# Diagonal keys by four masked copies on ScalarE, and the smallest upper blocks summed on GpSimd

### Which function is being tuned?

```python
smask = (np.bitwise_and(i[:, None], i[None, :]) == 0)
def layer(h, p):
    q, k, v = (h @ w + b for each of wq, wk, wv)          # 16 heads of 8
    scores = jnp.einsum('bhqd,bhkd->bhqk', q, k) * scale
    scores = scores * smask
    a = jax.nn.softmax(scores, axis=-1)
    att = jnp.einsum('bhqk,bhkd->bhqd', a, v)
    h = _ln(h + att @ wo + bo_, g1, be1)
    h = _ln(h + gelu(h @ w1 + b1_) @ w2 + b2_, g2, be2)
```

### What was edited?

The `kd` tile is written by four ScalarE copies of `keys`, each scaled by one column of a 0/1 table with one value for each partition; the transfers and the zeroing of `kd` are gone. GpSimd's list of blocks to sum now also holds the upper pieces of at most 32 columns, and VectorE's holds the others. The rest keeps its order.

```diff
-        sel = sb("sel", [128, HEADS])
+        sel = sb("sel", [128, HEADS + 4])
...
-        LOWP = [p for p in MAXP if p[1] < GAP[1]]
-        HIGHP = [p for p in MAXP if p[1] >= GAP[1]]
+        UPPER = sum(p[1] >= GAP[1] for p in MAXP)
+
+        SMALL = 32
+        LOWP = [p for p in MAXP if p[1] < GAP[1] or p[3] <= SMALL]
+        HIGHP = [p for p in MAXP if p[1] >= GAP[1] and p[3] > SMALL]
...
             def load_attention(it):
 
-                sp.wait_ge(s_kev, it + 1)
-                sp.sem_inc(s_past, 1)
-                sp.wait_ge(s_full, ONE + it * SUNITS)
-                for h in range(HEADS):
-                    p = slice(h * HD, (h + 1) * HD)
-                    sp.dma_start(kd[p, h % 4 * LO:(h % 4 + 1) * LO, :],
-                                 keys[p].rearrange("p (l j) -> p l j", l=LO)).then_inc(s_kx, 16)
                 sp.wait_ge(s_vev, ONE + it + 1)
...
-            sp.wait_ge(s_zero, 2)
+            sp.wait_ge(s_zero, 1)
...
-                pe.wait_ge(s_kx, it * 256 + 256)
+                pe.wait_ge(s_kx, it + 1)
...
                       ACT.Identity, bias=bk).then_inc(s_kev, 1)
+                    act.wait_ge(s_kev, n + 1)
+                    for m in range(4):
+                        last = A(kd[:, m * LO:(m + 1) * LO, :].rearrange("p l j -> p (l j)"), keys, ACT.Copy,
+                                 scale=sel[:, HEADS + m:HEADS + m + 1])
+                    last.then_inc(s_kx, 1)
...
                     if with_next and u == KEV_AFTER:
-                        act.wait_ge(s_kx, it * 256 + 256)
                         evacuate(it + 1, "k")
...
-                    high = k - (NMAX - len(HIGHP))
+                    high = k - (NMAX - UPPER)
...
-            for rows in (kd, vd):
-                P.memset(rows, 0.0).then_inc(s_zero, 1)
+            P.memset(vd, 0.0).then_inc(s_zero, 1)
...
-        "sel": (p[:, None] // LO == np.arange(HEADS)[None, :]).astype(np.float32),
+        "sel": np.concatenate([p[:, None] // LO == np.arange(HEADS)[None, :],
+                               p[:, None] // HD % 4 == np.arange(4)[None, :]], axis=1).astype(np.float32),
```

More of the change, by code:

```diff
@@ L296, in adaln_kernel @@
         s_vst = sem("v_stored")
-        s_kx = sem("diag_keys_loaded")
+        s_kx = sem("diag_keys_written")
         s_vx = sem("diag_values_loaded")
@@ L602, in den_by_token @@
                 for c, cols in enumerate(TILE_COLS):
-                    last = mm(acc[:, c * HEADS:(c + 1) * HEADS], q_t[:, cols], sel[:], start=True, stop=True)
+                    last = mm(acc[:, c * HEADS:(c + 1) * HEADS], q_t[:, cols], sel[:, 0:HEADS], start=True, stop=True)
                 last.then_inc(s_dtok, 1)
```

### Where does the old version spend its time?

How to read it: one execution, slowest core, us unless ns; L and a number is a source line. 1 busy time by engine, 2 the same in 40 slices (tenths; PEclk the granted TensorE clock), 3 DMA queues, 4 the chain that set the end, 5 groups by cost and what they waited for, 6 DMA issues and landing times.

```text
span 3473.0 us, 154754 instructions
## 1 busy us (share of the span) xinstructions
PE 2976.6 (86%) x67324; PEld 1935.1 (56%) x67324; DVE 2564.4 (74%) x9111; ACT 1787.6 (51%) x2037; POOL 1329.5 (38%) x2046
## 2 busy tenths in 40 slices
PE   5789888988998988898899898888988989855799
PEld 2656555665665665666566566556565656633333
DVE  3877778778778777878877878877787887735444
ACT  4354555564464555556556456555545545625222
POOL 2434533642642543454264254345335336400000
PEclk8899999999999999999999999999999999976899
DMA  3001101101101110110110111011011011020000
GB/s 110 8 26 48 40 11 49 48 7 45 49 24 28 48 28 24 49 45 6 48 49 22 29 49 27 25 49 37 14 48 48 3 48 40 3 97 0 6 9 9
DMA packets 60692, 117.62 MB, mean 34 GB/s; under 512 B 9841, under 2 KB 37873, under 8 KB 60065
## 3 DMA queue, kind: packets, MB, share of 16 engines
q1 hardware_dynamic: 56608, 95.58, 9.6%
q10 hardware_dynamic: 3456, 12.58, 1.3%
HBM read 66.18 MB, written 29.36 MB: 28 GB/s over the span
## 4 chain that ended last, share of the span: by engine, by line
PE 50%; DVE 30%; ACT 10%; issue 8%; DMA 1%; SPq 0%; DVEq 0%; ACTq 0%
PE acc L658 17%; PE ring L623 11%; DVE red L1034 10%; DVE red L1098 8%; PE ring L575 5%; ACT score L855 3%; DVE score L1070 3%; PE red L569 3%; PE acc L745 2%; PE acc L603 2%; PE ring L734 2%; PE ring L735 2%; ACT L763 2%; PE ring L586 1%; PE ring L515 1%
## 5 line engine op out<-in xcount | busy, mean ns | idle before, releaser
L623 PE MATMUL ring<-big 32*32 32x64 f32 (+5 forms) x26688 | 912.8, 291 | 178.1 <-issue 99.8
L658 PEld LDWEIGHTS acc<-score,big 32*32 32x32 f32 x37440 | 777.9, 135 | 314.1 <-issue 262.2
L658 PE MATMUL acc<-score,big 32*32 32x128 f32 (+6 forms) x37440 | 906.5, 248 | 48.2 <-issue 47.5
L1278 POOL TENSOR_TENSOR q_t<-q_t,score 128x64 f32<-128x64 f32 (+4 forms) x1728 | 860.1, 498 | 135.4
L623 PEld LDWEIGHTS ring<-big 32*32 32x32 f32 x26688 | 635.7, 136 | 465.1 <-issue 413.8
L1034 DVE TENSOR_TENSOR red<-red,score 128x32 f32<-128x32 f32 (+5 forms) x2520 | 759.8, 301 | 169.4 <-ACT score L855 98.4
L855 ACT ACTIVATE score<-ring 128x1024 f32<-128x1024 f32 (+3 forms) x456 | 419.8, 938 | 641.9 <-PE ring L623 641.7
L1070 DVE TENSOR_TENSOR score<-ring,score 128x64 f32<-128x64 f32 (+6 forms) x3312 | 662.8, 278 | 0.8
L875 ACT ACTIVATE score<-score 128x1024 f32<-128x1024 f32 (+3 forms) x456 | 430.2, 968 | 270.3 <-DVE score L1070 260.2
L1263 POOL TENSOR_TENSOR n_t<-big,n_t 128x1024 f32<-128x1024 f32 x24 | 56.8, 2365 | 1128.4 <-ACT n_t L870 1128.4
L1253 POOL TENSOR_TENSOR big<-big 128x512 f32<-128x512 f32 x240 | 301.9, 1258 | 449.3 <-DMA v_scratch<-big 432.3
(11 more groups left out here) (188 smaller groups left out, 2791.5 us busy)
## 6 DMA issues: line engine op xcount, KB each, us to landing
wb_s<-in_wb SPq DMA_DIRECT2D x24, 581.0 KB, 4.7
h_in<-h_scratch SPq DMA_DIRECT2D x24, 512.0 KB, 3.5
big<-big SPq DMA_DIRECT2D x384, 32.0 KB
v_scratch<-big SPq DMA_DIRECT2D x24, 512.0 KB, 2.8
big<-v_scratch SPq DMA_DIRECT2D x384, 32.0 KB
res<-h_scratch SPq DMA_DIRECT2D x24, 512.0 KB, 3.5
h_scratch<-att ACTq DMA_DIRECT2D x24, 512.0 KB, 3.3
wa_s<-in_wa SPq DMA_DIRECT2D x24, 193.5 KB, 2.5
```

The lines of the kernel that those rows point to most:

```text
L623: last = mm(view_block(dst[p, c:c + n], rs), kd[p, :, j], view_queries(qry[p, :], rs), start=True, stop=True)
L658: last = mm(view_queries(acc[p, :], rs), vd[p, :, j], view_block(score[p, col + off:col + off + n], rs), start=(j == 0), stop=(j == LAST_H ...
L1278: P.tensor_tensor(r, r, s, ALU.add).then_inc(s_den, 1)
```

### How fast was the old version?

| | |
|---|---|
| median of 3 runs | 3474.58 us (3465.28 to 3476.34) |
| the profiled execution | 3474.78 us, span 3473.0 us |
| TensorE matmul busy | 2976.6 us (86%) |
| VectorE busy | 2564.4 us (74%) |
| ScalarE busy | 1787.6 us (51%) |
| GpSimd busy | 1329.5 us (38%) |
| chain that ended last | PE 50%, DVE 30%, ACT 10%, issue 8% |

### Did it help?

Faster: a run takes 4.6% less time than it did.

The kernel takes 3311.26 us (median of 4 runs, 3309.82 to 3312.57) against 3469.93 us before (4 runs, 3463.61 to 3476.34). The ratio is 0.9543 with a 95% interval of 0.9520 to 0.9565: 158.7 us less, where 100 us had been forecast.

The account below looks back on a forecast made before the run. TensorE was taken as the bound until made to wait. 23 borders at 3.9 us are 90 us, plus some 10 us for VectorE's wait and the clock: 3475 less 100 is 3375 us, between 3338 and 3415 us in 8 of 10.

Parts of the forecast that it names:

- two gates: At the iteration border TensorE waits 3.96 us for the transfers before the scores; VectorE's upper sums are the next gate.
- the clock: TensorE behind the gap, granted clock 0.72 for 5 us: a little back, some 10 us together with part of the 24.7 us.
- The transfers' wait: Before the scores at each border: they could start 3.9 us earlier without transfers, 90 us over 23 borders.
- VectorE as the next gate: Behind score unit 0: upper sums until 1676.3 us, attention sum until 1678.2 us, just when unit 0 is done.
- The sums on GpSimd: About 24 upper blocks leave VectorE, 5.5 us; GpSimd takes 7.7 us for them, from 1659.5 to 1667 us.
- The copies: Four ScalarE copies of 1024 columns, 1.03 to 1.06 us each, 4.1 us together, ending before TensorE wants the queries.

### Why was the prediction too small: two gates told rightly, the clock mis-sized?

The main cause of the measured outcome: at the 23 borders between iterations two waits of TensorE stood one behind the other, for the transfers of the diagonal keys and for VectorE's upper sums, and only both parts together take the border's idle time away. The ScalarE copies without the smaller sums on GpSimd gave nothing (ratio 1.0007), the smaller sums on GpSimd without the copies gave 35 us, and together they gave 159 us. A second share, about a third of the gain as estimated below, is the clock: with the idle time, the time that TensorE ran at half clock (1.2 of 2.4 GHz) in the score phase fell from 9.8 to 2.8 us an iteration. (The score phase is the time from the first to the last score of an iteration.)

- The transfers' wait. The prediction read it from one border as 3.96 us and took it to go at all 23, for 90 us. The wait did go everywhere. Its mean before was 2.82 us, since at two of the borders it was nil (there the value product itself ran longer), so it gave 2.98 us a border, 69 us.
- VectorE as the next gate. The prediction held that the sums would hold TensorE as soon as the transfers did not. Right: with the copies alone TensorE waited 117.9 us over the span behind score unit 0 for the attention sum, where it had waited 24.7 us. With both parts 10.7 us of that wait were left.
- The sums on GpSimd. 5.5 us off VectorE were forecast and 5.47 us measured (18.66 to 13.19 us); GpSimd's slower additions ended in time, at the answering border of the kernel after at 1594.1 us, before VectorE had its own sum at 1597.9 us.
- The copies. 1.03 to 1.06 us each were forecast, taken from activations whose scale was a constant. These have a scale of one value a partition and took 1.134 us each, overlapping to 4.27 us. They ended in time: the queries were out at 1593.9 us, the value projection began at 1595.7 us. The Trainium skill, "ScalarE: Activation LUTs", gives in the section "What ACT_TABLE_LOAD costs" 186 ns and 0.833 ns a column, and about 93 ns more for each operand of one value a partition; for 1024 columns that is an estimate of 1.13 us by that page. The trace agrees.
- The clock. This step failed. The prediction looked at the 5 us behind the gap at one border, where the granted clock was 0.72, and put that and the wait for VectorE at "some 10 us together". Measured, they are 74 us. The prediction also kept the first score unit behind the gap at 3.3 us, where it took 1.92 us. At the border itself the faster score unit 0, the same 16 matmuls at a higher clock, gave 0.93 us and the wait for VectorE 0.56 us, 34 us over 23 borders. Behind it the score phase gave another 1.75 us an iteration, 40 us, and that was left out. The border that was read misled here: behind it the clock was at 1.00 after 5 us, while at 13 of the 23 borders more than 10 us at half clock followed the denominators' product. In two score phases of some 54 us the granted clock was 0.86 and 0.87 before, and 0.93 and 1.00 after.

  That the clock costs time apart from the wait was shown by filling the wait: four matmuls that nothing reads, put in the gap of the kernel with the small sums alone, made it 35 us faster; five such in the wait of the kernel with the copies alone gave some 28 us. It shows without a filling too: with the small sums alone, five iterations with 12.2 us at half clock behind the denominators' product took 51.5 us from there to the last score, the 18 with 0.4 us took 47.7 us, and two score phases behind waits of 3.05 and 3.35 us differed by 4.0 us with their clock. The Trainium skill, "TensorE: Matmul & The Clock Gate", section "HAM oscillation — how this bites in real kernels", tells of a kernel whose waits for transfers kept sending the clock down. The trace agrees: behind one of the waits here the granted clock was 0.50 for 4 us and 0.51 for the next 8 us.
- The start. It was left out: the first iteration also waited for sixteen transfers, with no value product beside them. Its first scores begin at 60.1 us in place of 68.2 us and its first value product at 117.1 us in place of 126.1 us, 9 us; with the copies alone it was 6.6 us.

The sum as measured is 69 us for the transfers' wait, 34 us for unit 0 and the wait behind it, 40 us in the rest of the score phase, 6 us in the value product, 9 us at the start and 3 us behind the iterations. The three terms of the border itself make 103 us, close to the forecast's 100 us, but by luck: one was put 21 us too high and the others 24 us too low. What carried the time out of the range is the rest of the score phase and the start.

How much of the 40 us is the clock can be estimated from the stretch between the denominators' product and the last score. Over the 23 iterations of the kernel before, it is 0.30 us longer for each microsecond of it at half clock; filling the wait of the kernel with the copies alone took 1.96 us off it with 4.6 us of half clock, 0.43 us each. (Filling the gap with the small sums alone changed the half clock in score unit 0, from 2.4 to 0.1 us, and not in this stretch, 3.0 us both times; the stretch fell by 0.34 us only.) With both parts of the change the half clock there fell from 7.7 to 2.8 us: by these prices an estimate of 1.5 to 2.1 us of the 1.75 us, so most or all of the 40 us. With unit 0, 21 us, the clock's share of the 159 us is then some 55 to 61 us.

What stays open: why waits of nearly the same length cost 12 us at half clock at some borders and almost none at others, and the exact share of the clock. No run changed the clock and nothing else in the kernel after.

### What carries over to other kernels?

Where a wait goes, ask what would hold the same instruction next, and change both together: each part alone may measure as nothing. Where TensorE waits a few microseconds in every iteration, price its clock over the whole phase behind the wait and not over its first microseconds, and over all iterations, not one: compare the durations of one fixed piece of work, and the granted clock over the phase, between iterations with and without a low clock. A cheap test is to fill the wait with matmuls that nothing reads.

### What did the runs show of the hardware?

The sixteen small transfers took 10.70 us to issue, some 0.67 us each, and in the first iteration the last one landed 2.4 us behind its issue; four copies of the same data on ScalarE took 4.27 us. On small pieces of the additions GpSimd is less behind VectorE than on larger ones: 251 against 199 ns for 32 columns, 729 against 432 ns for 256. Adding four matmuls that nothing reads at each of 23 borders made a kernel 1.0% faster (3440.81 to 3405.73 us). One microsecond of TensorE at half clock cost 0.3 to 0.4 us in the score phase of this kernel (the estimate above).
